# The stack built from xa in two copies, L1 of block 0 put out by VectorE, and h2 in halves

**Trace summary.** How to read it: one execution, slowest core, us unless ns; L and a number is a source line. 1 busy time by engine, 2 the same in 40 slices (tenths; PEclk the granted TensorE clock), 3 DMA queues, 4 the chain that set the end, 5 groups by cost and what they waited for, 6 DMA issues and landing times.

```text
span 466.8 us, 4589 instructions
## 1 busy us (share of the span) xinstructions
PE 405.0 (87%) x1240; PEld 230.1 (49%) x1240; DVE 356.1 (76%) x365; ACT 192.7 (41%) x241; POOL 325.3 (70%) x234
## 2 busy tenths in 40 slices
PE   0001949899899999999999999999999999989986
PEld 0000514454455555556555555555556565565562
DVE  5121626779858898899879787999876888899994
ACT  1113032224441652275237423734455347576443
POOL 5787777557786758886889888834469268639662
PEclk9999988899999999999999999999999999999999
DMA  3857949967999997999999979997976999999920
GB/s 63 145 84 142 181 56 205 233 165 170 241 236 246 216 228 183 220 235 244 229 215 230 234 179 224 233 236 203 238 182 141 233 227 221 235 242 249 253 58 2
DMA packets 42558, 90.51 MB, mean 194 GB/s; under 512 B 16044, under 2 KB 21483, under 8 KB 42532
## 3 DMA queue, kind: packets, MB, share of 16 engines
q1 hardware_dynamic: 28797, 80.80, 71.6%
q10 hardware_dynamic: 8615, 8.09, 7.6%
q0 software_dynamic: 5120, 1.32, 6.5%
HBM read 88.90 MB, written 1.28 MB: 193 GB/s over the span
## 4 chain that ended last, share of the span: by engine, by line
PE 58%; DVE 11%; POOL 9%; issue 8%; DMA 8%; ACT 3%; SPq 1%; ACTq 1%; DVEq 0%; POOLq 0%
PE p_h L820 34%; PE p_n L820 15%; POOL G L526 6%; PE p_x L800 6%; DVE ring L661 5%; DMA xa<-xs_scratch 3%; DMA ring<-xs_scratch 2%; POOL zl L540 2%; PE p_x L887 2%; DMA G<-in_emb,idx_all 1%; DVE placed L661 1%; DVE zl L630 1%; SPq L513 1%; PE p_n L859 1%; ACT zh L1006 1%
## 5 line engine op out<-in xcount | busy, mean ns | idle before, releaser
L540 POOL TENSOR_TENSOR zl<-ring,zh 128x1024 fp32r<-128x1024 f32 x61 | 144.7, 2387 | 81.3 <-ACT zh L1006 77.0
L526 POOL DMA_INDIRECT G<-in_emb,idx_all x160 | 163.2, 1020 | 49.7 <-issue 40.4
L661 DVE TENSOR_TENSOR ring<-p_n,ring 128x1024 f32<-128x1024 f32 x147 | 174.6, 1217 | 13.7 <-ACT p_n L1032 10.4
L1006 ACT ACTIVATE zh<-ring 128x1024 fp32r<-128x1024 f32 x81 | 85.2, 1056 | 131.9 <-DVE ring L661 124.5
L820 PE MATMUL p_h<-ring,w2s 128*128 128x512 f32 x264 | 125.3, 607 | 6.6 <-DVE ring L661 5.4
L820 PE MATMUL p_n<-placed,w1s 125*128 125x512 f32 (+2 forms) x192 | 91.7, 602 | 0.0
L661 DVE TENSOR_TENSOR placed<-xa,p_x 125x1024 f32<-125x1024 f32 (+2 forms) x45 | 54.8, 1217 | 38.8 <-PE p_x L800 35.2
L820 PEld LDWEIGHTS p_h<-ring,w2s 128*128 128x128 f32 x264 | 50.8, 193 | 56.3 <-issue 44.6
L820 PE MATMUL p_h<-zh,w2l 128*128 128x512 f32 x180 | 69.3, 466 | 1.2 <-ACT h2s L1040 1.2
L800 PE MATMUL p_x<-stack,put 103*125 103x512 f32 (+3 forms) x116 | 51.8, 528 | 12.7 <-DVE stack L635 9.7
L820 PE MATMUL p_h<-zh,w2h 128*128 128x512 f32 x180 | 56.6, 395 | 0.0
(11 more groups left out here) (110 smaller groups left out, 291.2 us busy)
## 6 DMA issues: line engine op xcount, KB each, us to landing
ring<-xs_scratch SPq DMA_DIRECT2D x294, 256.0 KB, 6.8
xa<-xs_scratch ACTq DMA_DIRECT2D x21, 156.0 KB
G<-in_emb,idx_all POOLq DMA_INDIRECT x160
x<-xs_scratch ACTq DMA_DIRECT2D x14, 156.0 KB
xs_scratch<-xT ACTq DMA_DIRECT2D x16, 64.0 KB
dw_sb<-in_dw SPq DMA_DIRECT2D x4, 200.0 KB
xa<-xs_scratch SPq DMA_DIRECT2D x3, 156.0 KB
xa<-in_dw ACTq DMA_DIRECT2D x2, 156.2 KB
```

The lines of the kernel that those rows point to most:

```text
L526: nc.gpsimd.indirect_dma_start(G[:, b % 2, DIM * f:DIM * (f + 1)], None, emb[:, :], bass.IndirectOffsetOnAxis(idx_all[:, b, f:f + 1], 0)). ...
L540: nc.gpsimd.tensor_tensor(low_of(s), z_of(s), high_of(s).bitcast(F32), ALU.subtract).then_inc(s_low_pool, 1)
L661: nc.vector.tensor_tensor(z_of(s), by, x, ALU.mult).then_inc(s_z, 1)
L1006: nc.scalar.activation(high_of(s), z_of(s), ACT.Copy).then_inc(s_zh, 1)
```

**Starting point.**

| what | value |
|---|---|
| median of three runs | 467.68 us |
| profiled execution, its own time | 468.59 us |
| span of the profile, first to last instruction | 466.8 us |
| mean granted TensorE clock | 0.989 |
| TensorE busy | 405.0 us (87%), 1240 matmuls |
| VectorE busy | 356.1 us (76%) |
| GpSimd busy | 325.3 us (70%) |
| ScalarE busy | 192.7 us (41%) |
| DMA | 90.51 MB, mean 194 GB/s |
| matmuls of line 820 (tiles) in the chain that ended last | 34% (L2) and 15% (L1) of the span |

**Computes.**

```python
e = emb_table[feat_index]                       # 512 x 39 x 16
flat = e.reshape(e.shape[0], -1)
linear_part = flat @ linear_w + linear_b
x0 = e
h1 = relu(einsum('bhd,bmd,ohm->bod', x0, x0, conv_w1) + conv_b1[None, :, None])   # 128 channels
nxt, hi1 = split(h1, 2, axis=1)
h2 = relu(einsum('bhd,bmd,ohm->bod', nxt, x0, conv_w2) + conv_b2[None, :, None])  # 128 channels
res = concatenate([hi1, h2], axis=1).sum(axis=2)
y = relu(bn(flat @ deep_w1 + deep_b1));  y = relu(bn(y @ deep_w2 + deep_b2))      # 400 wide, over the batch
return concatenate([linear_part, res, y], axis=1) @ out_w + out_b
```

**Modification.**

- The buffer `x2` and its two loads per block are gone. `high_x` makes two ScalarE copies out of `xa[0:39]`, one to stack rows 0 to 38 and one to rows 64 to 102. `low_x` reads `xa`. The rows between are zeroed once, in all three buffers of the stack.
- `load_x` counts the first copy of x on a semaphore of its own (`s_first_x`), which is all that `high_x` waits for. `load_fields` no longer waits for the stack of the block before.
- VectorE does the three steps of L1 of block 0 (`out_of_first_l1`).
- `out_of_l2` does one half of h2 after the other; the first matmul of the next block's L2 waits half by half.
- Places are moved: x tiles of blocks 1 to 3, copied tiles of blocks 0 and 1, split tiles of blocks 0 to 2 (one fewer in block 0, one from GpSimd to VectorE in block 2), transposes of block 2 one tile later, statistics and coefficients of the deep part, the final sum one tile earlier. `placed` has four buffers for three.

```diff
-X_AT = {0: [6, 7, 10, 11, 15, 16], 1: [4, 9, 10, 12, 14, 16], 2: [0, 2, 5, 8, 10, 13], 3: [0, 2, 5, 8, 10, 13],
+X_AT = {0: [6, 7, 10, 12, 14, 16], 1: [4, 9, 10, 12, 13, 16], 2: [0, 2, 4, 8, 9, 13], 3: [0, 2, 5, 8, 10, 13],
...
-P_AT = {0: [4, 24, 25], 1: [21, 23], 2: [20, 25], 3: [17, 20, 25], 4: [17, 20, 25], 5: [], 6: [], 7: []}
-DVE_LOW = {-1: [], 0: [2, 8, 12, 25], 1: [1, 6, 15, 23], 2: [16, 20, 25], 3: [20, 25], 4: [20, 25], 5: [1, 8, 15, 16],
+P_AT = {0: [22, 24, 25], 1: [20, 23], 2: [20, 25], 3: [17, 20, 25], 4: [17, 20, 25], 5: [], 6: [], 7: []}
+DVE_LOW = {-1: [], 0: [2, 9, 13, 25], 1: [1, 8, 15, 23], 2: [16, 20, 22, 25], 3: [20, 25], 4: [20, 25],
...
-POOL_LOW = {-1: [], 0: [13], 1: [5, 8, 11, 17, 21], 2: [1, 3, 7, 11, 21, 24], 3: [1, 3, 7, 11, 16, 21, 24],
+POOL_LOW = {-1: [], 0: [], 1: [5, 6, 11, 17, 21], 2: [1, 3, 7, 11, 24], 3: [1, 3, 7, 11, 16, 21, 24],
...
-T_AT = {0: 14, 1: 9, 2: 6, 3: 6, 4: 6, 5: 5}
+T_AT = {0: 15, 1: 9, 2: 6, 3: 6, 4: 6, 5: 5}
-T1_PE, T1_ACT, XA1_ACT, HIGH_X1_ACT, LOW_X1 = (-1, 4), (-1, 2), (-1, 5), (0, 2), (0, 2)
+T1_PE, T1_ACT, XA1_ACT, HIGH_X1_ACT, LOW_X1 = (-1, 4), (-1, 1), (-1, 5), (0, 3), (0, 2)
-RING, PLACED_RING, HIGH_RING, LOW_RING = 8, 3, 6, 7
+RING, PLACED_RING, HIGH_RING, LOW_RING = 8, 4, 6, 7
-END = [(7, 17), (7, 4), (7, 15), (7, 15), (7, 16), (7, 16)]
+END = [(7, 16), (7, 4), (7, 15), (7, 15), (7, 16), (7, 16)]
-D1S = [(5, 24), (5, 27), (6, 22), (6, 23)]
-D1E = [(6, 26), (6, 25), (6, 28), (6, 28)]
+D1S = [(5, 22), (5, 27), (6, 22), (6, 23)]
+D1E = [(6, 26), (6, 25), (6, 26), (6, 28)]
...
         def load_x(eng, b):
-            for at in (0, HIGH_AT):
-                eng.dma_start(x2[at:at + FIELDS, :], xs_rows(b * FIELDS, FIELDS, 1)).then_inc(s_x2, 16)
             for g in range(3):
-                eng.dma_start(xa[FIELDS * g:FIELDS * (g + 1), b % 2, :], xs_rows(b * FIELDS, FIELDS, 1)).then_inc(s_xa, 16)
+                eng.dma_start(xa[FIELDS * g:FIELDS * (g + 1), b % 2, :],
+                              xs_rows(b * FIELDS, FIELDS, 1)).then_inc(s_xa if g else s_first_x, 16)
             eng.dma_start(xa[3 * FIELDS:, b % 2, :], xs_rows(b * FIELDS, EXTRA, 1)).then_inc(s_xa, 16)
...
-            nc.vector.memset(x2[:, :], 0.0).then_inc(s_zero, 1)
+            nc.vector.memset(stack[32:HIGH_AT, :, :].bitcast(F32), 0.0).then_inc(s_zero, 1)
...
+            def out_of_first_l1():
+                dve.wait_ge(s_small, SMALL)
+                dve.wait_ge(s_mm, LAST_X[0] + 1)
+                nc.vector.tensor_scalar(hi[NEXT:128, :], p_n[0][NEXT:128, :], b1_sb[NEXT:128, :], 0.0, ALU.add, ALU.max).then_inc(s_hi, 1)
+                dve.wait_ge(s_hi, 1)
+                nc.vector.tensor_scalar(p_n[0][NEXT:128, :], p_n[0][0:NEXT, :], b1_dup[NEXT:128, :], 0.0, ALU.add, ALU.max).then_inc(s_dup, 1)
+                dve.wait_ge(s_dup, 1)
+                nc.vector.tensor_scalar(p_n[0][0:NEXT, :], p_n[0][0:NEXT, :], b1_dup[0:NEXT, :], 0.0, ALU.add, ALU.max).then_inc(s_n, 1)
...
                 if kind == 'x' and t == 0:
                     pe.wait_ge(s_low_x, b + 1)
+                    pe.wait_ge(s_high_rows, b + 1)
...
-                    if first and b:
-                        pe.wait_ge(s_h2, b)
                 def mm(c, w, x, start=False, stop=False):
+                    if start and layer == 2 and b:
+                        pe.wait_ge(s_h2, CHUNKS * (b - 1) + c + 1)
...
             def load_fields(b):
                 own_wait(sc, s_xs, XS_LANDED * (b + 1))
-                own_wait(sc, s_low_x, b)
...
             def high_x(b):
-                sc.wait_ge(s_x2, X2_LANDED * (b + 1))
+                sc.wait_ge(s_first_x, 16 * (b + 1))
...
-                nc.scalar.activation(stack[:, b % 3, :], x2[:, :], ACT.Copy).then_inc(s_high_x, 1)
+                nc.scalar.activation(stack[0:FIELDS, b % 3, :], xa[0:FIELDS, b % 2, :], ACT.Copy).then_inc(s_high_x, 1)
+                nc.scalar.activation(stack[HIGH_AT:STACK, b % 3, :], xa[0:FIELDS, b % 2, :], ACT.Copy).then_inc(s_high_rows, 1)
...
-                nc.scalar.activation(h2s[:, :], p_h2[:, :], ACT.Relu, bias=b2_sb[:, :]).then_inc(s_h2, 1)
+                for c in range(CHUNKS):
+                    nc.scalar.activation(h2s[:, BANK * c:BANK * (c + 1)], p_h2[:, BANK * c:BANK * (c + 1)], ACT.Relu,
+                                         bias=b2_sb[:, :]).then_inc(s_h2, 1)
...
-            works = [((-1, 5), lambda: (sc.wait_ge(s_small, SMALL), hi_out_of_l1(0), second_n(0), first_n(0)))]
-            works += each(SQ_ACT, square) + each(T_ACT, out_of_transposes) + each(XA_ACT, load_fields) + each(HIGH_X_ACT, high_x)
+            works = each(SQ_ACT, square) + each(T_ACT, out_of_transposes) + each(XA_ACT, load_fields) + each(HIGH_X_ACT, high_x)
...
+            sc.wait_ge(s_small, SMALL)
             for s in range(len(SEQ)):
```

More of the change, by code:

```diff
@@ L224, in build @@
         xa = sb("xa", [3 * FIELDS + EXTRA, 2, TOK])
-        x2 = sb("x2", [STACK, TOK])
+        deep_sums = sb("deep_sums", [HID_K, TOK])
         stack = sb("stack", [STACK, 3, TOK], F32R)
@@ L255, in pre @@
         def pre(t):
-            return (x2[0:HID_K, :] if t < 2 else xa[0:HID_K, (BLOCKS - 2) % 2, :])[:, BATCH * (t % 2):BATCH * (t % 2 + 1)]
+            return (deep_sums[:, :] if t < 2 else xa[0:HID_K, (BLOCKS - 2) % 2, :])[:, BATCH * (t % 2):BATCH * (t % 2 + 1)]
         act = flatT[0:HID_K + 1, 0:HID_T, :]
@@ L304, in build @@
         s_xs = sem("s_xs")
-        s_x2 = sem("s_x2")
+        s_first_x = sem("s_first_x")
+        s_high_rows = sem("s_high_rows")
         s_xa = sem("s_xa")
@@ L384, in build @@
         XS_LANDED = 16 * len(XS_PARTS)
-        XA_LANDED, X2_LANDED = 16 * 4, 16 * 2
+        XA_LANDED = 16 * 3
         W1_RUNS = [(t, p, n, SOURCE[t][p]) for t in range(X_TILES)
@@ L532, in low_x @@
                 own_wait(pool, s_high_x, b + 1)
-                nc.gpsimd.tensor_tensor(stack[0:FIELDS, b % 3, :], x2[0:FIELDS, :], stack[0:FIELDS, b % 3, :].bitcast(F32),
+                nc.gpsimd.tensor_tensor(stack[0:FIELDS, b % 3, :], xa[0:FIELDS, b % 2, :], stack[0:FIELDS, b % 3, :].bitcast(F32),
                                         ALU.subtract).then_inc(s_low_x, 1)
@@ L634, in low_x @@
                 dve.wait_ge(s_high_x, b + 1)
-                nc.vector.tensor_tensor(stack[0:FIELDS, b % 3, :], x2[0:FIELDS, :], stack[0:FIELDS, b % 3, :].bitcast(F32),
+                nc.vector.tensor_tensor(stack[0:FIELDS, b % 3, :], xa[0:FIELDS, b % 2, :], stack[0:FIELDS, b % 3, :].bitcast(F32),
                                         ALU.subtract).then_inc(s_low_x, 1)
@@ L655, in product @@
                 if kind == 'x':
+                    dve.wait_ge(s_first_x, 16 * (b + 1))
                     dve.wait_ge(s_xa, XA_LANDED * (b + 1))
@@ L687, in sum_h2 @@
             def sum_h2(b):
-                dve.wait_ge(s_h2, b + 1)
+                dve.wait_ge(s_h2, CHUNKS * (b + 1))
                 sum_d(h2_sum[:, :], h2s[:, :], b).then_inc(s_h2_sum, 1)
+            def out_of_first_l1():
[6 more added lines that the diff above has]
+                nc.vector.tensor_scalar(p_n[0][0:NEXT, :], p_n[0][0:NEXT, :], b1_dup[0:NEXT, :], 0.0, ALU.add, ALU.max).then_inc(s_n, 1)
             def sum_hi(b):
@@ L726, in coefficients @@
                 nc.vector.tensor_tensor(shift[:, layer, :], vec[:, 3 * layer + 2, :], bn_p[:, 4, :], ALU.subtract).then_inc(s_coef, 1)
-            works = each(LOW_X_DVE, low_x) + each(SQ_DVE, low_squares) + each(HI_SUM, sum_hi) + each(H2_SUM, sum_h2)
+            works = [((-1, X_TILES - 1), out_of_first_l1)] + each(LOW_X_DVE, low_x) + each(SQ_DVE, low_squares) + each(HI_SUM, sum_hi) + each(H2_SUM, sum_h2)
             works += each(STAT1_AT, lambda t: statistics(0, t)) + each(STAT2_AT, lambda t: statistics(1, t))
@@ L744, in _ @@
             for c in range(CHUNKS):
-                dve.wait_ge(s_h2, BLOCKS + c)
+                dve.wait_ge(s_h2, CHUNKS * (BLOCKS - 1) + c + 1)
                 dst = h2_sum[:, ROWS * (BLOCKS - 1):] if c == 0 else h2_last[:, :]
@@ L996, in high_x @@
                     sc.wait_ge(s_place, placed_by + 1)
-                nc.scalar.activation(stack[:, b % 3, :], x2[:, :], ACT.Copy).then_inc(s_high_x, 1)
+                elif b == 0:
+                    sc.wait_ge(s_zero, 4)
+                nc.scalar.activation(stack[0:FIELDS, b % 3, :], xa[0:FIELDS, b % 2, :], ACT.Copy).then_inc(s_high_x, 1)
+                nc.scalar.activation(stack[HIGH_AT:STACK, b % 3, :], xa[0:FIELDS, b % 2, :], ACT.Copy).then_inc(s_high_rows, 1)
             def high_part(s):
@@ L1048, in deep_bias @@
                     sc.wait_ge(s_act, HID_T)
-                elif t < 2:
-                    sc.wait_ge(s_low_x, BLOCKS)
-                else:
+                elif t >= 2:
                     sc.wait_ge(s_z, LAST_X[BLOCKS - 2] + 1)
```

2 lines of the change are left out of this document (1 added, 1 removed).

**Forecast.** TensorE, saturated from 145 us, bounds the kernel; the question was how much earlier that part starts. 3.6 + 1.9 - 0.31 - 0.47 + 0.42 = 5.1 us gained, forecast median 462.6, own range 460.0 to 464.8.

**After the run.** The edit saved 0.68% of the run time.

| | before | after |
|---|---|---|
| median, runs on the same chip | 467.71 us (466.04 to 468.5) | 464.71 us (463.82 to 466.19) |
| profiled execution, span | 468.59, 466.8 us | 464.01, 462.2 us |
| TensorE busy | 405.0 us, x1240 | 403.8 us, x1238 |
| VectorE, GpSimd, ScalarE busy | 356.1, 325.3, 192.7 us | 362.8, 319.2, 198.2 us |
| DMA | 90.51 MB | 87.95 MB |

The ratio of the medians is 0.9932, with a 95% interval of 0.991 to 0.9954: 2.1 to 4.2 us faster, 3.0 by the medians. Read the pair for where, and the medians for how much.

A forecast was written before the change was run, and what follows sets the result against it.

The forecast's parts named there:

- The loads, 3.6 us: Block 1: with four loads for six, x lands by 77 and the placement at 83.17 moves to 79.6, gaining 3.6 us.
- The clock, 1.9 us: TensorE from 83.17 to 107.92: without the 2.49 us hole, 24.75 us become 22.8 at full clock, gaining 1.9.
- The relus: L1 of block 0 on VectorE, 1.25 us each: first L2 tile moves from 68.94 to about 68.25, 0.7 sooner.
- Block 0's early gain, counted at nothing: First x of block 0 lands one DMA sooner, but block 1's transposes wait for the gather; counted at nothing.
- h2 in halves: TensorE's 1.21 us wait before block 1: first matmul needs only the first half, gaining 0.42 at 125.33; 0 at 415.59.
- The second copy, 0: ScalarE's second high copy, 1.06 us per block, is hidden, just in time in block 4; counted at 0.
- Rival (c): The second high copy isn't hidden in ScalarE's stretch of each block: 2.3 us slower, 470.0; chance 0.08.
- The final sum one tile earlier and the moved statistics I count at 0, with 0.5 either way: Moving the final sum and the statistics was to change the time by 0, with 0.5 us either way.
- (a): Block 1's loads stay late, last x at 80.3, and the clock falls: 1.1 us gained, 466.5; chance 0.12.
- (b): TensorE's hole before 83.17 goes but the clock falls anyway: 3.2 us gained, 464.5; chance 0.12.
- (d): The larger first memset holds GpSimd off and delays the gathers: 2.4 us lost, 465.0; chance 0.03.
- (e): Subtractions of VectorE and GpSimd collide less and one late hole closes too: 461.2 or less; chance 0.05.

The follow-up runs named there:

- four loads alone: The kernel before with only the stack copied twice from xa and four loads per block; 464.71 us, ratio 0.9908 to before.
- second execution of after: The changed kernel unaltered, run and profiled again beside others on the same chip; 464.98 us, ratio 0.9932 to before.
- short filler: The kernel before with five unread fp32 128x256 matmuls in TensorE's hole before 83.17; 466.99 us, ratio 0.9988 to before.
- six loads: The changed kernel with the two removed x loads per block put back, into a buffer nothing reads; 467.78 us, ratio 0.9976 to before.
- late coefficients: The changed kernel with the first deep layer's coefficients two tiles later, run twice; 463.08 and 463.37 us, ratios 0.9911 and 0.9898 to before.
- third copy: The changed kernel with one more unread ScalarE copy in every block; 465.53 us, ratio 0.9954 to before.
- early start: The changed kernel, coefficients later, block 0 relus split by bank, five unread matmuls in the first hole, low_x sooner, sum later, gathers throttled less; 461.76 us, ratio 0.9866 to before.
- relus on VectorE: The kernel before with only L1 of block 0 moved to VectorE (out_of_first_l1); 467.64 us, ratio 0.9979 to before.
- first trial of the early start: The changed kernel, coefficients later, block 0 relus split by bank, nine unread matmuls in the first hole, low_x sooner, sum later; 463.34 us, ratio 0.9911 to before.
- long filler: The kernel before with five unread fp32 128x512 matmuls in TensorE's hole before 83.17; 468.62 us, ratio 1.0022 to before.

**Why the prediction was right, and where not.**

The direction and the mechanism were right, the forecast of 462.6 was 2.1 us too low.

- **The loads, 3.6 us.** Right, and by themselves the whole gain (four loads alone). x1 was forecast at 79.6 and stands at 78.69, in the second execution of after at 79.68. One step was off without harm: `low_x` was to end at 77.3 however early x lands, but GpSimd was free for it at 73.20 and not at 74.89, it ended at 75.63, and x0 didn't wait for it.
- **The clock, 1.9 us.** Right, some 0.3 too large: 1.62 in the short filler. After, the stretch from x1 to the last placement is 22.96 us (101.65 less 78.69) at 1.00. The last x tile, begun at 100.33, ends 0.4 us later. I had tied the clock to the late loads; the six loads show that they are two things: there the loads are late as well, but TensorE's idle time is 0.79 twice, and the clock stays.
- **The relus.** 0.45 us at the first L2 tile, forecast 0.7. VectorE needs 1.29 us for one, ScalarE 1.11 and 1.08, and the new tables' hole without the relus is 5.88 against 5.42 since the p17 placement has left it. The Trainium skill (Perfetto Trace Analysis, Optimizing Scalar/DVE Operations) makes the difference of the engines' access overheads on PSUM 74 ns. The whole instructions differ by about 0.2 us per relu here; how much of that is overhead no run shows.
- **Block 0's early gain, counted at nothing.** The transposes of block 1 wait for the gathers in before (0.91 us, to 60.81) and in the second execution of after (1.39, to 60.41); in its profiled one they stand at 60.16 without a wait. Between executions these gathers move by as much, so up to 0.65 of the 5.71 us is chance.
- **h2 in halves.** 0.34 at block 1 (1.21 to 0.87), forecast 0.42. At the tail, where I forecast 0, it is the same 0.34 with late coefficients (1.21 to 0.87).
- **The second copy, 0.** Right, and as close as I said: in block 4 of after the placed tile's copy (ScalarE) ends at 289.82 and its product (VectorE) starts at 289.84, where the earlier trace rows have 1.03 us between them. Rival (c) falls with it; the third copy shows where it would have begun.
- **"The final sum one tile earlier and the moved statistics I count at 0, with 0.5 either way": the term that was mis-sized.** The last column has 338.36 for before and 339.48 for after: 1.1 us lost where I had written "the same intervals as now". The coefficients two tiles earlier cost 1.5 (late coefficients), from TensorE's wait at 450.92 (before 454.88) to the final sum after gains 0.6, and 0.3 of blocks 1 to 4 I didn't trace. I had given no row for this term, and not looked at what stands behind the moved work on VectorE: 4.9 us pass in it there, with one `TENSOR_SCALAR` of 1.53 and one of 1.41, just ahead of the half tile that TensorE needs next. Had I named what is queued behind the moved instructions, as I did for the relus, I would have seen it.
- **"Nothing after 65 us hangs on an absolute time": wrong**, the gathers of block 2 do in part (waits of 1.44 in four loads alone, 0.73 in the early start). It cost nothing only because the tables moved the transposes.
- **The remaining 1.0 us of the 2.1** I put down to the early part; for the medians this isn't shown. Block 1 of after starts at 119.62 in one execution and at 120.61 in the other: 0.26 of it stands ahead of the first L2 tile, 0.72 in its pair, which took 5.98 and 6.70 us. I had worked from rows of a single execution. The windows of after, and below them those of its second execution (columns as in the earlier trace rows), show what differs:

```profile
65.00:66.00 1.00, 0.00 (x0) 0.00 (x0) 0.96 (x2) 0.00 (x0) 0.70 (x2) 0.81 0.22 9
72.00:73.00 1.00, 1.00 (x3) 0.48 (x2) 0.97 (x2) 0.98 (x2) 0.87 (x1) 0.78 1.05 236
...
67.00:68.00 1.00, 0.00 (x0) 0.00 (x0) 1.00 (x2) 0.00 (x0) 0.69 (x2) 0.67 0.88 172
74.00:75.00 1.00, 1.00 (x4) 0.51 (x3) 0.97 (x2) 0.00 (x0) 1.00 (x1) 0.92 1.10 249
```

  Between these windows the clock is 0.50. So it was low from about 65.6 to 72.4 us in the one and from about 67.3 to 74.2 in the other, as long in both, but in the first more of this lay in the hole, where TensorE had nothing to do.
- **Rivals (a), (b), (d), (e).** VectorE no longer waits for `xa`; the clock doesn't fall again behind the first hole; the late wait for the transposes is still there (1.18 at 309.86, before 1.12). The memset of the stack takes 2.62 us, and the gather that starts inside it 0.94, like those after it. The Trainium skill (SBUF — State Buffer, SBUF: two separate sides) has VectorE and GpSimd share a port pair under an exclusive lock; no run here shows a memset that holds it against a gather.

**What to carry to other kernels.**

Where one engine is saturated to the end, the change is worth what it does to the time at which that begins; measure this time and the length of the rest apart, and a change of several parts comes apart too. A small job moved on an engine costs what is queued behind it, not its own length. An idle time of microseconds on TensorE can cost itself and then the clock (1.6 us after the hole of 2.49), so work that nobody reads can pay in it, if it is no longer than the hole; by the medians this was not told apart from no gain.

**What the runs showed of the hardware.**

- Around idle times of 5.4 us, and after idle times of 2.49 (before) and 2.52 (relus on VectorE), TensorE's granted clock was 0.50 (1.2 GHz) for some microseconds. After 0.6 to 0.8, 1.44 (four loads alone), 1.55 (after, at 410.55) and even 2.24 us (the first trial of the early start, before 61.23) it stayed 1.00. But in the long filler it fell to 0.50 behind a wait of 1.35, two microseconds after one of 0.34. So the length of one idle time alone didn't decide it.
- After the first hole of 5.43 the low stretch was as long in both executions of after but began 1.7 us later in the second, so that the first L2 tile pair took 5.98 us in one and 6.70 in the other.
- An fp32 matmul of 128x512 ran as two instructions of 0.43 us at full clock (18 in 7.89 us), one of 128x256 as two of 0.22.
- A VectorE instruction on 100x4 elements mostly took 0.16 to 0.19 us, but the two `TENSOR_SCALAR` of the first deep layer's coefficients took 1.53 and 1.41 in after (1.34 and 1.41 in its second execution), 1.13 and 0.17 in before, 1.53 and 0.17 and then 1.08 and 0.17 with late coefficients. Why was not tried.
